# The 192-to-48 channel mix reads y back from DRAM with channels on partitions

## The edit

`y` is stored to a DRAM buffer `y_px` group by group while the convolution runs, and is read back with channels on partitions: channels 0 to 127 into `wide` (all 16 steps), channels 128 to 191 into `narrow` (8 of 16 steps at once, the other 8 in two loads during the mix). The two halves of the pixels go to the two halves of the partitions of the result. TensorE multiplies them in 16 steps of four matmuls, without turning anything; ScalarE adds the bias as it copies the result over the pixels already used. The result is stored to DRAM (`x1_px`), and after the last store it is read back, rows on partitions, in one load for each pair of planes and one for the 16 planes that are needed last. `mix` becomes `cat`, with the channel outermost. All buffers of these stages share one area. Per image this is 12.6 MB of stores and 12.6 MB of loads for y, and 3.1 MB each way for the mixed channels. `mix16` of x_0 is folded into the weights before and after.

```diff
@@ memory @@
-        mix = sb("mix", [128, W, C1 + 1])
-        work_r = sb("work_r", [128, 4, C0 * W])
         FT = len(range(0, KW, WB)) * 128
-        work_f = sb("work_f", [128, 2 * FT + 2 * C0 * KW])
-        boxed = sb("boxed", [128, NBOX, H + 2])
-        hop = sb("hop", [128, 4, 512])
+        NR, NWF, NHOP, NCAT, NBX = 4 * C0 * W, 2 * FT + 2 * C0 * KW, 4 * 512, (C1 + 1) * W, NBOX * (H + 2)
+        area = sb("area", [128, NR + NWF + NHOP + NCAT + NBX])
+        at_f, at_hop, at_cat, at_box = NR, NR + NWF, NR + NWF + NHOP, NR + NWF + NHOP + NCAT
+        work_r = area[:, 0:at_f].rearrange("p (i x) -> p i x", i=4)
+        work_f = area[:, at_f:at_hop]
+        hop = area[:, at_hop:at_cat].rearrange("p (i x) -> p i x", i=4)
+        cat = area[:, at_cat:at_box].rearrange("p (c w) -> p c w", c=C1 + 1)
+        boxed = area[:, at_box:at_box + NBX].rearrange("p (j h) -> p j h", j=NBOX)
+        STEPS, PX = 16, 512
+        KEPT = 8
+        at_s1 = STEPS * 2 * PX
+        wide = area[:, 0:at_s1].rearrange("p (i s x) -> p i s x", s=2, x=PX)
+        narrow = area[:, at_s1:at_s1 + KEPT * PX].rearrange("p (i x) -> p i x", x=PX)
+        assert at_s1 + KEPT * PX <= at_cat + C1 * W
...
+        y_px = nc.dram_tensor("y_px", [C, H * W], f32, kind="Internal").ap()
+        x1_px = nc.dram_tensor("x1_px", [C1, H * W], f32, kind="Internal").ap()
...
+        Y_PARTS = [(0, 64), (64, 128), (128, 156), (156, 186), (186, 192)]
+        Y_LAST = [(c1 + CG - 1) // CG - 1 for _, c1 in Y_PARTS]
+        y_stored = [sem(f"y_stored{b}") for b in range(len(Y_PARTS))]
+        CATS = [(c, c + 2) for c in range(C0, C1, 2)] + [(0, C0)]
+        cat_in = [sem(f"cat_in{i}") for i in range(len(CATS))]
...
@@ the DMA queue (SyncE) @@
+            def y_out_and_in(n):
+                def y_in(b):
+                    c0, c1 = Y_PARTS[b]
+                    groups = Y_LAST[b] - (Y_LAST[b - 1] if b else -1)
+                    sp.wait_ge(y_stored[b], n * 16 * groups + 16 * groups)
+                    if c1 <= 128:
+                        src = y_px[c0:c1].rearrange("c (s i x) -> c s i x", s=2, x=PX)
+                        for side in range(2):
+                            for i in range(0, STEPS, 8):
+                                sp.dma_start(wide[c0:c1, i:i + 8, side, :], src[:, side, i:i + 8, :]).then_inc(S["wide_in"], 16)
+                    else:
+                        for side in range(2):
+                            at_px = side * STEPS * PX
+                            sp.dma_start(area[64 * side + c0 - 128:64 * side + c1 - 128, at_s1:at_s1 + KEPT * PX],
+                                         y_px[c0:c1, at_px:at_px + KEPT * PX]).then_inc(S["narrow_in"], 16)
+
+                for g in range(G):
+                    sp.wait_ge(S["y_out"], n * G + g + 1)
+                    part = min(b for b in range(len(Y_PARTS)) if g <= Y_LAST[b])
+                    sp.dma_start(y_px[group(g)].rearrange("c (h w) -> h c w", w=W), image[:, group(g), :]).then_inc(y_stored[part], 16)
+                    for b in range(3):
+                        if g == Y_LAST[b] + 2:
+                            y_in(b)
+                y_in(3)
+                y_in(4)
+
+            def x1_out_and_in(n):
+                top = x1_px.rearrange("o (s i x) -> o s i x", s=2, x=PX)
+
+                def out_steps(a, b):
+                    sp.wait_ge(S["mixed_copied"], n * STEPS + b)
+                    for side in range(2):
+                        sp.dma_start(top[:, side, a:b, :], wide[64 * side:64 * side + C1, a:b, 0, :]).then_inc(S["x1_stored"], 16)
+
+                def narrow_late(k, name):
+                    for side in range(2):
+                        at_px = (side * STEPS + KEPT + 4 * k) * PX
+                        sp.dma_start(area[64 * side:64 * side + 64, at_s1 + 4 * k * PX:at_s1 + 4 * (k + 1) * PX],
+                                     y_px[128:C, at_px:at_px + 4 * PX]).then_inc(S[name], 16)
+
+                for a in range(0, STEPS - 2, 2):
+                    out_steps(a, a + 2)
+                    if a == 2:
+                        narrow_late(0, "narrow_3")
+                    if a == 6:
+                        narrow_late(1, "narrow_4")
+                out_steps(STEPS - 2, STEPS - 1)
+                out_steps(STEPS - 1, STEPS)
+                sp.wait_ge(S["x1_stored"], n * 288 + 288)
+                for i, (c0, c1) in enumerate(CATS):
+                    sp.dma_start(cat[:, c0:c1, :], x1_px[c0:c1].rearrange("c (h w) -> h c w", w=W)).then_inc(cat_in[i], 16)
+
             with sp.Fori(0, N - 1) as n:
+                y_out_and_in(n)
+                x1_out_and_in(n)
...
@@ TensorE @@
-                def mix_pair(p):
-                    for name in ("turned_a", "turned_b"):
-                        pe.wait_ge(S[name], n * 32 + 2 * p + 2)
-                    if p >= 1:
-                        pe.wait_ge(S["mixed_copied"], n * 16 + p)
-                    for half in range(2):
-                        for side in range(2):
-                            last = mm(ps[64 * side:64 * side + 64, 0, :], w1s[:, half, :],
-                                      work_r[0:HALF, (2 * p + side) % 4, half * 512:(half + 1) * 512],
-                                      start=half == 0, stop=half == 1)
+                def mix_step(i):
+                    if i >= 4:
+                        pe.wait_ge(S["mixed_copied"], n * STEPS + i - 3)
+                    if i == KEPT:
+                        pe.wait_ge(S["narrow_3"], n * 32 + 32)
+                    if i == KEPT + 4:
+                        pe.wait_ge(S["narrow_4"], n * 32 + 32)
+                    for side in range(2):
+                        mm(ps[64 * side:64 * side + 64, 2 + i % 4, :], w1s[:, 0, :], wide[:, i, side, :],
+                           start=True, stop=False, skip_group_check=True)
+                    for side in range(2):
+                        rows = slice(64 * side, 64 * side + 64)
+                        last = mm(ps[rows, 2 + i % 4, :], w1s[rows, 1, :], narrow[rows, i % KEPT, :],
+                                  start=False, stop=True, skip_group_check=True)
                     last.then_inc(S["mixed"], 1)
 
-                def turn_mixed(p):
-                    pe.wait_ge(S["mixed_copied"], n * 16 + p + 1)
-                    if p == 0:
-                        pe.wait_ge(S["mix_ready"], n + 1)
-                    else:
-                        pe.wait_ge(S["mix_out"], n * 16 + p)
-                    for i in range(4):
-                        last = turn(ps[:, 1, i * 128:(i + 1) * 128], hop[:, 2 + p % 2, i * 128:(i + 1) * 128], ident)
-                    last.then_inc(S["mixed_turned"], 1)
-
-                def turn_columns(b):
-                    if b >= 3:
-                        pe.wait_ge(S["turned_a"], n * 32 + b - 2)
-                        pe.wait_ge(S["turned_b"], n * 32 + b - 2)
-                    for half in range(2):
-                        for i in range(4):
-                            last = turn(ps[0:HALF, 2 + 2 * (b % 3) + half, i * 128:(i + 1) * 128],
-                                        image[:, half * HALF:(half + 1) * HALF, 8 * (b // 2) + 2 * i + b % 2], ident)
-                    last.then_inc(S["y_turned"], 1)
-
-                for b in range(3):
-                    turn_columns(b)
                 pe.wait_ge(S["mix_w"], n + 1)
-                for half in range(2):
-                    last = mm(ps[:, 1, 64:64 + C1], mrep[:, half, :], w1s[:, half, 0:C1], start=half == 0, stop=half == 1)
+                for side in range(2):
+                    rows = slice(64 * side, 64 * side + 64)
+                    mm(ps[rows, 1, 64:65], w1s[:, 0, :], col1[:, 1, 0:1], start=True, stop=False, skip_group_check=True)
+                    last = mm(ps[rows, 1, 64:65], w1s[rows, 1, :], col1[rows, 1, 1:2], start=False, stop=True, skip_group_check=True)
                 last.then_inc(S["mix_bias"], 1)
-                for p in range(16):
-                    mix_pair(p)
-                    if p >= 1:
-                        turn_mixed(p - 1)
-                    for b in (2 * p + 3, 2 * p + 4):
-                        if b < 32:
-                            turn_columns(b)
-                turn_mixed(15)
-                pe.wait_ge(S["mix_out"], n * 16 + 16)
+                pe.wait_ge(S["wide_in"], n * 128 + 128)
+                pe.wait_ge(S["narrow_in"], n * 96 + 96)
+                for i in range(STEPS):
+                    mix_step(i)
+                pe.wait_ge(S["mix_ready"], n + 1)
 
 
                 def plane_1(u):
                     k, p = divmod(u, PAIRS)
                     if u >= 4:
                         pe.wait_ge(S["plane_1_out"], n * 2 * PAIRS + u - 3)
+                    for i, (c0, c1) in enumerate(CATS):
+                        if c0 == FIRST[k] + 2 * p:
+                            pe.wait_ge(cat_in[i], n * 16 + 16)
                     for i in range(2):
```

(126 more changed lines are left out.)

13 lines of the change are left out of this document (5 added, 8 removed).

## The computation

```python
x = x + conv3x3(group_norm(x), w, b)            # one 3x3 kernel shared by all channels; this x is called y below
v = group_norm(y)                               # 32 groups of 6 channels
x1 = einsum('nchw,oc->nohw', v, conv1_w)        # the mix: 192 -> 48 channels
x_0, x_05, x_1 = x1[:, :16], x1[:, 16:32], x1[:, 32:48]
F = frft2d(x_05); mag, pha = abs(F), angle(F)   # fractional Fourier transform of each plane
mag_out = mix16(conv3x3(mag * mask1) * mask1 + mix16(mag * mask2) * mask2); pha_out = mix16(pha)
a = abs(ifrft2d(mag_out * exp(1j * pha_out)))
f = rfft2(x_1); b = irfft2(mix16(abs(f)) * exp(1j * mix16(angle(f))))
x = y + einsum('nchw,oc->nohw', concat([mix16(x_0), a, b]), conv2_w)   # 48 -> 192 channels
```

## Where the time went without the edit

| | |
|---|---|
| time, median of 3 runs | 6573.6 us (6572.8 to 6582.98) |
| profiled execution, its own time | 6589.99 us |
| span of the profile | 6588.2 us |
| TensorE busy (matmul) | 5993.7 us, 91% |
| VectorE busy | 4070.1 us, 62% |
| ScalarE busy | 2129.2 us, 32% |
| GpSimd busy | 784.1 us, 12% |
| bytes moved by DMA | 410.90 MB, mean 62 GB/s |
| granted clock of TensorE, mean | 0.955 of 2.4 GHz |

### One profiled run, no edit

The page is one execution under the profiler, slowest core; times in us unless marked ns, Lnnn a source line. Parts: engine busy times, 40 slices in busy tenths (PEclk is TensorE's granted clock), DMA queues, the critical chain, the costliest instruction groups (busy, mean ns, idle before and its releaser), DMA issues.

```text
span 6588.2 us, 92890 instructions
## 1 busy us (share of the span) xinstructions
PE 5993.7 (91%) x32150; PEld 4598.4 (70%) x32150; DVE 4070.1 (62%) x7492; ACT 2129.2 (32%) x3376; POOL 784.1 (12%) x613
## 2 busy tenths in 40 slices
PE   7899898999989989899898998989989899898988
PEld 4675856768577685776857768577685776857767
DVE  6655676556766557565575655656556565565754
ACT  1422414224142342422324233242332423324142
POOL 0200202002020020200202002020020200202011
PEclk9999999999999999999999999999999999999998
DMA  3050050500405014050140502305023050220502
GB/s 87 1 148 7 13 142 1 154 1 21 134 1 154 1 34 121 1 154 1 44 111 1 154 1 57 98 1 154 1 65 90 1 154 1 78 77 1 154 1 77
DMA packets 796842, 410.90 MB, mean 62 GB/s; under 512 B 9569, under 2 KB 796081, under 8 KB 796209
## 3 DMA queue, kind: packets, MB, share of 16 engines
q1 hardware_dynamic: 796336, 404.29, 22.8%
HBM read 202.93 MB, written 201.33 MB: 61 GB/s over the span
## 4 chain that ended last, share of the span: by engine, by line
issue 87%; POOL 10%; PE 2%; POOLq 0%; DVE 0%; ACT 0%; DVEq 0%; ACTq 0%
POOL work_r L789 1%; POOL work_r L785 1%; POOL work_r L793 1%; POOL work_r L803 1%; POOL mix L835 1%; POOL work_f L803 1%; POOL work_f L793 1%; POOL work_f L785 1%; PE ps L632 1%; POOL work_r L797 1%; POOL work_f L797 1%; POOL work_f L789 1%; PE ps L574 0%; PE ps L575 0%; PE ps L590 0%
## 5 line engine op out<-in xcount | busy, mean ns | idle before, releaser
L396 PE MATMUL ps<-image,band 128*128 128x384 f32 x2048 | 853.7, 499 | 5.9 <-ACT image L641 5.9
L397 PE MATMUL ps<-image,band 128*128 128x381 f32 x2048 | 834.4, 489 | 0.0
L398 PE MATMUL ps<-image,band 128*128 128x381 f32 x2048 | 829.4, 487 | 0.0
L970 DVE SCALAR_TENSOR_TENSOR image<-ps,rstd,image 128x768 f32<-128x768 f32 x512 | 516.8, 1009 | 464.2 <-PE ps L398 464.2
L632 PE MATMUL ps<-blk_o,work_r 98*128 98x128 f32 x6144 | 708.5, 276 | 12.5 <-DVE image L1176 12.3
L641 ACT ACTIVATE image<-image,nmean 128x768 f32<-128x768 f32 x512 | 431.3, 922 | 890.7 <-DVE dev L949 764.7
L632 PEld LDWEIGHTS ps<-blk_o,work_r 98*128 98x128 f32 x6144 | 692.9, 192 | 26.7 <-DVE image L1176 26.7
L785 POOL TENSOR_TENSOR work_r<-work_r 128x512 f32<-128x512 f32 x64 | 80.8, 1262 | 4869.2 <-ACT work_r L693 4869.2
L397 PEld LDWEIGHTS ps<-image,band 128*128 128x128 f32 x2048 | 395.5, 193 | 278.9 <-issue 13.6
L398 PEld LDWEIGHTS ps<-image,band 128*128 128x128 f32 x2048 | 393.6, 192 | 272.1 <-issue 10.6
L396 PEld LDWEIGHTS ps<-image,band 128*128 128x128 f32 x2048 | 386.2, 193 | 247.9 <-ACT image L641 7.5
(11 more groups left out here) (205 smaller groups left out, 9096.0 us busy)
## 6 DMA issues: line engine op xcount, KB each, us to landing
image<-x SPq DMA_DIRECT2D x256, 768.0 KB, 9.0
out<-image SPq DMA_DIRECT2D x256, 768.0 KB, 7.9
table<-tables SPq DMA_DIRECT2D x1, 1098.0 KB, 5.0
work_r<-once SPq DMA_DIRECT2D x1, 334.0 KB, 5.4
w1t_sb<-w_t SPq DMA_DIRECT2D x1, 36.0 KB, 4.5
work_r<-w_t SPq DMA_DIRECT2D x1, 36.0 KB, 2.1
wraw<-l_w SPq DMA_DIRECT2D x1, 4.5 KB, 5.2
wraw<-l_b SPq DMA_DIRECT2D x1, 0.5 KB, 4.9
```

The source lines that it names most:

```text
L396: mm(o, band[:, 1, :], image[:, c, :], start=True, stop=False)
L397: mm(o[:, :, 1:W], band[:, 0, :], image[:, c, 0:W - 1], start=False, stop=False)
L398: last = mm(o[:, :, 0:W - 1], band[:, 2, :], image[:, c, 1:W], start=False, stop=True)
L970: v.scalar_tensor_tensor(y, o, rstd0[:, g:g + 1], y, ALU.mult, ALU.add).then_inc(S["y_out"], 1)
```

## Timing with the edit

Change in run time: -4.6%.

The changed kernel takes 6274.45 us (median of 4 runs, 6268.53 to 6275.94) against 6575.75 us before: a ratio of 0.9539, 95% interval 0.9522 to 0.9555, 4.6% faster. The prediction said 6230 us.

What follows compares the result with a forecast made beforehand. TensorE was taken to bound the changed stretch: 8 + 31 + 7 + 6 = 52 us per image in place of 75.7, 376 us less over 16, 6200 us. Raised to 6230 us for the last stores, 8 times in 10 between 6040 and 6520.

Steps and rivals of the forecast that it cites:

- this bound and this removal: Between convolution and first transform TensorE bounds the kernel at 75.7 us per image; the turns, about 44 us of it, go away.
- The start of the mix: Waiting for y: 37.7 MB at 269 GB/s end at 2221 us, some 8 us after the mix begins in the old kernel.
- a margin of 30 us for the whole kernel: Loads of y depend on the last stores, so the likeliest time was raised from 6200 to 6230 us.
- Longer runs may be quicker: Reading y back in longer runs may beat 269 GB/s, giving about 6060 us.
- The rival: The DMA queue can't be filled: at 154 GB/s the kernel takes about 7900 us; chance of slower 0.18.
- The mix: On TensorE, 16 groups of eight instructions at 1.94 us, 31 us per image.
- the allowance for late loads and a lower clock: 6 us per image for late narrow loads and TensorE starting at a lower clock behind two waits.
- The way through DRAM behind the mix: Last store and first load of mixed channels, estimated at 3.5 us each, 7 us together per image.
- the forecast's own sum: Per image 52 us in place of 75.7, so 23.5 us less, 16 times: 376 us, giving 6200 us.

## Afterwards

### Why the prediction was right in direction and 44 us too low

**The main cause.** The gain comes from the 320 turns per image (transposes on TensorE that bring channels onto partitions, and back) that TensorE, the bound of this stage, no longer makes. The stretch from the end of the convolution to the first transform fell from 80.1 to 59.9 us per image, 16 times 20.2 us, and nothing behind it changed by more than 0.4 us. With the turns put back as idle work the changed kernel took 6811 us in its one run, more than the 6573 us of the kernel before, and its mix 73.0 us in place of 37.4 us. The prediction named this bound and this removal, and both hold.

**The start of the mix was the term that was mis-sized.** The prediction let the mix begin 8 us after the point at which TensorE used to begin the turns; it begins 13.2 us after it (17.2 us against 4.0 us from the end of the convolution). It took these 8 us from a sum by volume: 37.7 MB at 269 GB/s, the mean rate of the transfers before. By numbers that came near, since the queue was indeed full from the start of the convolution to the mix, with a DMA share of 1.04 at 261 GB/s (the stretch in us, busy us of the engines, granted clock, DMA share, GB/s):

```profile
1984.00:2131.00 147.00, 129.86 (x412) 77.66 (x412) 101.35 (x269) 29.49 (x38) 0.00 (x0) 0.93 1.04 261
```

But the volume is not what sets the start. By the same sum 8.3 MB less would have brought the mix forward by 31 us; with 8.3 MB of early stores left out it began 1.1 us earlier, and the kernel took 6267 us against 6274 us. That the start was missed by only 5 us is luck in good part.

What sets it is the end of the queue. The second wide load (64 channels on 64 neighbouring partitions) moves at 212 GB/s, not 269, and holds up the stores behind it for 20 us; and the last 1.2 MB can be loaded only when the stores of their channels have landed. With the wide loads spread over every second partition the wait for data before the mix fell from 8.9 to 4.3 us and the kernel took 6224 us. With the last loads freed from the last stores, and issued ahead of the last four of them, it fell to 3.5 us and the kernel took 6183 us. The prediction had put the dependence on the last stores into a margin of 30 us for the whole kernel; with the place in the queue that comes with it, it costs about 91 us, 5.7 us per image.

The prediction also left out the weights. The turns of the first columns used to fill the time in which the statistics become weights. Without them nothing can run before the bias is ready, 8.3 us after the convolution, 4.3 us after the first turn used to begin. That is no part of the miss, since it lies within the 8 us that were allowed and the data comes later still; it is a floor that quicker transfers can't get under.

**"Longer runs may be quicker" was wrong.** The prediction's lower case, 6060 us, rested on the 2 KB pieces of the loads of y, and would have had the mix begin about when the turns used to, under the floor of 4.3 us that the weights set. The pieces were slower than the 512 byte transfers (212 against 297 GB/s), and neither loads that the program cuts into pieces of 512 bytes (201 GB/s) nor 4 KB more between the rows in DRAM (211 GB/s) changed that much. The partitions did: 64 neighbouring partitions take 212 GB/s, every second one of 128 takes 391 GB/s, in 2 KB packets both times. The Trainium skill (SBUF — State Buffer, Door 1: The DMA port swizzle) says that partitions 0 to 63, like 64 to 127, reach 8 of the 16 ports through which DMA reaches the buffer, about 218 GB/s at most, and 0 to 127 reach all 16. The traces agree, with 215 and 212 GB/s for the two halves and 391 GB/s for 64 rows spread over the 128.

**The rival did not come.** The strongest case against the forecast was a queue that can't be filled, 7900 us. It could be filled: its share was 1.05 to 1.10 during the convolution, at 297 GB/s while the transfers had rows on partitions. The share of 0.45 that the kernel before shows over its convolution was a full queue for some 46 us and an idle one for the last 70, not a limit, as two stretches of its trace show (busy us of the engines, granted clock, DMA share, GB/s):

```profile
2082.00:2128.00 46.00, 46.00 (x140) 27.18 (x139) 35.54 (x91) 13.58 (x18) 0.00 (x0) 0.95 1.09 287
2136.00:2206.00 70.00, 70.00 (x223) 41.71 (x222) 49.13 (x116) 13.96 (x18) 0.00 (x0) 1.00 0.00 1
```

**The other terms held.** The mix and the allowance for late loads and a lower clock were 31 + 6 = 37 us; the mix takes 37.4 us, of which 32 us are 16 steps of 2.02 us, and the rest the half clock at the start of the mix and a stall for a late load (2.1 us in the mean). The half clock is read from the trace only: the first three groups of four matmuls take 5.7 us where three groups at the full clock take 3.0 us. The way through DRAM behind the mix was put at 7 us, an estimate, and takes 5.3 us. The sum is 13.2 + 37.4 + 5.3 = 55.9 us per image where 52 were forecast. These 3.9 us x 16 = 62 us are most of what the forecast's own sum (6200 us) fell short of 6274 us.

### What to carry to other kernels

Turning data through DRAM pays where TensorE is the bound and the queue has idle time in an earlier stage, as the profile's DMA share by stretch shows. Where the queue can be filled, judge the added traffic by the last load that the next stage needs: what stands right before it in the queue, and which store it has to wait for. Here 8.3 MB of early stores cost nothing that could be measured. When work is taken off the bound, look at what it used to hide (here the computation of the weights) and at the clock: with the turns gone TensorE is nearly idle behind the convolution and starts the mix at the lower level.

### What the runs showed of the hardware that was not expected

- The rate of a load depends on the partitions that it covers: 2 KB packets to 64 neighbouring partitions took 161 ns (212 GB/s), to every second of 128 partitions 84 ns (391 GB/s), with the same bytes, source and packets. A load to 64 neighbouring partitions that was alone in the queue moved at 208 GB/s.
- A slow load holds up SyncE's issue of what comes behind it: four stores of 384 KB took 20 us to issue behind a wide load at 212 GB/s, a single one of them up to 7.0 us, and 11.9 us, the pace of the convolution, behind a load at 391 GB/s, a single one at most 1.7 us.
- TensorE's first matmuls of the mix ran at the lower of its two levels (four matmuls in 1.98 us, then 1.08 us). The level fell while TensorE was nearly idle behind the convolution, before the wait for data began: the granted clock was 0.66 between 2115 and 2120 and 0.50 between 2121 and 2129. With the wait cut from 9.90 to 4.45 us the first four matmuls still took 1.98 us.
